# First attention: own values of the first key block as rounded pairs in three passes, own values of the second block in the bias row's buffer

## What was changed

The own values of the first key block, and the shared ones of that block, which lie beside them in the same projection, are kept as an F32R pair `v_front` of 640 columns; DVE writes HI and then LO for each half. The turned own probabilities of the first block become an F32R pair `pt_front`: ACT writes HI and copies the second block's to `pt_rear` in an instruction of its own, and DVE then writes LO (`turned_own_lo`), which raises the semaphore that `weigh_own` waits on. `weigh_own` multiplies the first block in three F32R passes and leaves the second block as it was. The second block's own values lie in `row`, the buffer of a bias row; the load of the row for the next feed-forward therefore waits until the first attention is over (X2) and not only until the first feed-forward is (X1). The weight loads behind it in the same queue wait with it.

```diff
--- before.py
+++ after.py
@@ -171,10 +171,12 @@
             with ExitStack() as s:
 
                 qk = [sb(s, f"qk{i}", [P, 6, SEQ], F32R) for i in (HI, LO)]
-                lvv = sb(s, "lvv", [P, 2, GH * HD])
-                vs = [sb(s, f"vs{i}", [P, 2, HD], F32R) for i in (HI, LO)]
+                v_front = [sb(s, f"v_front{i}", [P, LVW], F32R) for i in (HI, LO)]
+                v_rear = row
+                vs_rear = [sb(s, f"vs_rear{i}", [P, HD], F32R) for i in (HI, LO)]
                 pt_pair = [sb(s, f"pt_pair{i}", [P, 2, 3, P], F32R) for i in (HI, LO)]
-                pt_own = sb(s, "pt_own", [P, 3 * P])
+                pt_front = [sb(s, f"pt_front{i}", [P, 2 * P], F32R) for i in (HI, LO)]
+                pt_rear = sb(s, "pt_rear", [P, P])
                 o_pair = [sb(s, f"o_pair{i}", [P, 2, SEQ], F32R) for i in (HI, LO)]
                 o_own = [sb(s, f"o_own{i}", [P, 2, SEQ], F32R) for i in (HI, LO)]
                 lqT = [sb(s, f"lqT{i}", [P, TOKENS], F32R) for i in (HI, LO)]
@@ -905,6 +907,7 @@
         a_turned = sem("a_turned")
         a_v_hi = sem("a_v_hi")
         a_pt_own = sem("a_pt_own")
+        a_own_pt_hi = sem("a_own_pt_hi")
         a_pt_hi = sem("a_pt_hi")
         a_pt_lo = sem("a_pt_lo")
         a_pv_own = sem("a_pv_own")
@@ -945,7 +948,7 @@
 
             def values_before(self):
 
-                return 2 * (self.g * BATCH + self.batch)
+                return 3 * (self.g * BATCH + self.batch)
 
             def paired(self):
 
@@ -1123,9 +1126,9 @@
                 pe.wait_ge(a_pt_lo, before.number() + 1)
                 pe.wait_ge(a_own_lo, before.number() + 1)
                 to = bank[OB][:, :].rearrange("p (e q) -> p e q", e=2)
-                product(to, lambda p: vs[p][:, 0, :],
+                product(to, lambda p: v_front[p][:, GH * HD:LVW],
                         lambda p: pt_pair[p][:, :, 0:2, :].rearrange("p e b q -> p e (b q)"), True, False)
-                product(to[:, :, P:SEQ], lambda p: vs[p][:, 1, :],
+                product(to[:, :, P:SEQ], lambda p: vs_rear[p][:, :],
                         lambda p: pt_pair[p][:, :, 2, :], False, True).then_inc(a_pv_pair, 1)
 
             def weigh_own():
@@ -1138,9 +1141,9 @@
                 else:
                     pe.wait_ge(a_own_lo, before.number() + 1)
 
-                nc.tensor.matmul(bank[OB][:, 0:SEQ], lvv[:, 0, col:col + P], pt_own[:, 0:2 * P],
-                                 start=True, stop=False)
-                nc.tensor.matmul(bank[OB][:, P:SEQ], lvv[:, 1, col:col + P], pt_own[:, 2 * P:3 * P],
+                product(bank[OB][:, 0:SEQ], lambda p: v_front[p][:, col:col + P],
+                        lambda p: pt_front[p][:, :], True, False)
+                nc.tensor.matmul(bank[OB][:, P:SEQ], v_rear[:, col:col + P], pt_rear[:, :],
                                  start=False, stop=True).then_inc(a_pv_own, 1)
 
             def output(k, done):
@@ -1273,7 +1276,8 @@
 
             def turned_own():
                 act.wait_ge(a_turned, before.inst(1)[0] + 1)
-                nc.scalar.copy(pt_own[:, :], bank[PT][:, 0:3 * P]).then_inc(a_pt_own, 1)
+                nc.scalar.copy(pt_front[HI][:, :], bank[PT][:, 0:2 * P])
+                nc.scalar.copy(pt_rear[:, :], bank[PT][:, 2 * P:3 * P]).then_inc(a_own_pt_hi, 1)
 
             def pair_hi():
                 act.wait_ge(a_pv_pair, before.pair() + 1)
@@ -1403,6 +1407,11 @@
                 nc.vector.tensor_tensor(lo, bank[PT][:, 0:3 * P], hi.bitcast(F32),
                                         ALU.subtract).then_inc(a_pt_lo, 1)
 
+            def turned_own_lo():
+                dve.wait_ge(a_own_pt_hi, before.number() + 1)
+                nc.vector.tensor_tensor(pt_front[LO][:, :], bank[PT][:, 0:2 * P], pt_front[HI][:, :].bitcast(F32),
+                                        ALU.subtract).then_inc(a_pt_own, 1)
+
             def pair_lo():
                 dve.wait_ge(a_pair_hi, before.pair() + 1)
                 hi, lo = [o_pair[i][:, :, :].rearrange("p e q -> p (e q)") for i in (HI, LO)]
@@ -1419,16 +1428,23 @@
                 tt, half = divmod(i, 2)
                 f, fs = st.fill(i)
                 dve.wait_ge(a_proj, f + 1)
-                if half == 0:
-                    nc.vector.tensor_copy(lvv[:, tt, 0:HALF], bank[fs][:, 0:HALF]).then_inc(a_proj_free, 1)
-                    return
                 own = GH * HD - HALF
-                shared = bank[fs][:, own:HALF]
-                nc.vector.tensor_copy(vs[HI][:, tt, :], shared).then_inc(a_v_hi, 1)
-                nc.vector.tensor_copy(lvv[:, tt, HALF:GH * HD], bank[fs][:, 0:own])
-                dve.wait_ge(a_v_hi, st.values_before() + tt + 1)
-                nc.vector.tensor_tensor(vs[LO][:, tt, :], shared, vs[HI][:, tt, :].bitcast(F32),
-                                        ALU.subtract).then_inc(a_proj_free, 1)
+                if tt == 0:
+                    cols = slice(half * HALF, (half + 1) * HALF)
+                    hi, lo = [v_front[p][:, cols] for p in (HI, LO)]
+                    nc.vector.tensor_copy(hi, bank[fs][:, 0:HALF]).then_inc(a_v_hi, 1)
+                    dve.wait_ge(a_v_hi, st.values_before() + half + 1)
+                    nc.vector.tensor_tensor(lo, bank[fs][:, 0:HALF], hi.bitcast(F32),
+                                            ALU.subtract).then_inc(a_proj_free, 1)
+                elif half == 0:
+                    nc.vector.tensor_copy(v_rear[:, 0:HALF], bank[fs][:, 0:HALF]).then_inc(a_proj_free, 1)
+                else:
+                    shared = bank[fs][:, own:HALF]
+                    nc.vector.tensor_copy(vs_rear[HI][:, :], shared).then_inc(a_v_hi, 1)
+                    nc.vector.tensor_copy(v_rear[:, HALF:GH * HD], bank[fs][:, 0:own])
+                    dve.wait_ge(a_v_hi, st.values_before() + 3)
+                    nc.vector.tensor_tensor(vs_rear[LO][:, :], shared, vs_rear[HI][:, :].bitcast(F32),
+                                            ALU.subtract).then_inc(a_proj_free, 1)
 
             turn_of = None if st.last_group else st.g
             if lagging(st):
@@ -1450,6 +1466,8 @@
                 pair_lo()
             if st.heads:
                 inverses(1)
+            if lagging(st):
+                turned_own_lo()
             for t in next_applied(st):
                 ln_apply(dve, 16 + t, t % 2, x[:, t, :], normed[:, t, :])
             if st.key:
@@ -2135,7 +2153,7 @@
                     st_loop.load(sp, j, flat(W_A0 + len(BEFORE) + g * G_CHUNKS + j), g)
             for j in range(len(TAIL)):
                 st_tail.load(sp, j, flat(W_F1 - len(TAIL) + j))
-            sp.wait_ge(x_written, X1)
+            sp.wait_ge(x_written, X2)
             sp.dma_start(row[:, :], rows_in[0]).then_inc(row_loaded, 16)
             for j in range(F1_CHUNKS):
                 st_f1a.load(sp, j, flat(W_F1 + j))
```

## What the kernel has to compute

```python
q = (x @ w_q).reshape(bsz, q_len, H, HD).transpose(0, 2, 1, 3)      # H = 32, HD = 128
v = (x @ w_v).reshape(bsz, q_len, KVH, HD).transpose(0, 2, 1, 3)    # KVH = 8, shared by 4 heads
...
lv = (x @ w_lv).reshape(bsz, q_len, LH, HD).transpose(0, 2, 1, 3)   # a head's own values
...
attn = _causal_attn(q, k, v, SCALE)
lat = _causal_attn(q, lk, lv, SCALE)
...
return attn @ w_o + lat @ w_lo
```

## Baseline

| | before |
|---|---|
| time, median of 3 (lowest to highest) | 1792.02 us (1790.3 to 1793.99) |
| the profiled execution: time, span | 1789.53 us, 1787.7 us |
| PE matmul busy, share of the span | 1726.3 us, 97% |
| DVE busy | 1169.4 us, 65% |
| ACT busy | 1075.1 us, 60% |
| POOL busy | 916.4 us, 51% |
| DMA | 65.77 MB, mean 37 GB/s |

### One profiled run, no edit

The page is one execution under the profiler, slowest core; times in us unless marked ns, Lnnn a source line. Parts: engine busy times, 40 slices in busy tenths (PEclk is TensorE's granted clock), DMA queues, the critical chain, the costliest instruction groups (busy, mean ns, idle before and its releaser), DMA issues.

```text
span 1787.7 us, 32013 instructions
## 1 busy us (share of the span) xinstructions
PE 1726.3 (97%) x10988; PEld 1501.7 (84%) x10988; DVE 1169.4 (65%) x3498; ACT 1075.1 (60%) x3013; POOL 916.4 (51%) x1169
## 2 busy tenths in 40 slices
PE   7989999999999999999999999999999998899798
PEld 6788999998998999899899899989878776677567
DVE  6675566566557656755665665676566676888756
ACT  3356656566656666655665664666553264888964
POOL 4555545455544555554555554545532255877850
PEclk9999999999999999999999999999999999999999
DMA  4300011012001101200110110020021121000101
GB/s 145 110 24 13 15 58 42 1 42 61 13 19 54 42 1 48 65 1 19 56 40 1 60 54 1 19 72 24 1 65 54 42 59 48 2 2 2 42 7 48
DMA packets 35424, 65.77 MB, mean 37 GB/s; under 512 B 4032, under 2 KB 4672, under 8 KB 35264
## 3 DMA queue, kind: packets, MB, share of 16 engines
q1 hardware_dynamic: 35264, 63.73, 11.6%
HBM read 61.62 MB, written 2.10 MB: 36 GB/s over the span
## 4 chain that ended last, share of the span: by engine, by line
PE 69%; ACT 11%; DVE 10%; issue 6%; POOL 3%; DMA 1%; SPq 0%; DVEq 0%; POOLq 0%; ACTq 0%
PE bank L367 57%; PE bank L1118 4%; ACT s L1264 2%; PE bank L1141 2%; PE bank L1752 2%; ACT W L263 1%; PE bank L1143 1%; DVE h L765 1%; PE bank L1723 1%; DVE work L1376 1%; DVE W L269 1%; ACT s L1818 1%; DVE work L1367 1%; PE bank L1739 1%; ACT qk L1255 1%
## 5 line engine op out<-in xcount | busy, mean ns | idle before, releaser
L1505 POOL TENSOR_TENSOR qk<-work,qk 128x512 fp32r<-128x512 f32 (+1 forms) x160 | 188.7, 1179 | 474.8 <-ACT qk L1255 474.7
L1497 POOL TENSOR_TENSOR work<-work,table 128x512 f32<-128x512 f32 (+1 forms) x160 | 190.0, 1187 | 110.5 <-ACT work L1250 110.4
L1264 ACT ACTIVATE s<-s,neg_max 128x128 f32<-128x128 f32 (+1 forms) x512 | 228.0, 447 | 1.9 <-DVE neg_max L1390 1.9
L1271 ACT CAST pt_pair<-bank 128x384 fp32r<-128x384 f32 x128 | 61.8, 482 | 249.3 <-PE bank L1118 249.3
L367 PE MATMUL bank<-W,o_own 128*128 128x512 f32 x768 | 200.6, 396 | 0.0
L1255 ACT CAST qk<-work 128x512 fp32r<-128x512 f32 (+1 forms) x160 | 92.5, 578 | 178.9 <-DVE work L1376 178.9
L367 PE MATMUL bank<-W,xnA 128*128 128x320 f32 (+1 forms) x1056 | 195.5, 339 | 3.4 <-DVE xnA L352 2.6
L367 PE MATMUL bank<-W,o_pair 128*128 128x512 f32 x768 | 197.5, 399 | 0.0
L1367 DVE TENSOR_TENSOR work<-bank,table 128x512 f32<-128x512 f32 (+1 forms) x160 | 101.9, 637 | 130.6 <-ACT work L1250 128.7
L367 PEld LDWEIGHTS bank<-W,xnA 128*128 128x128 f32 x1056 | 166.1, 189 | 17.6 <-DVE xnA L352 3.7
L367 PE MATMUL bank<-qk 128*128 128x256 f32 (+1 forms) x768 | 166.1, 352 | 0.9 <-POOL qk L1505 0.9
(11 more groups left out here) (124 smaller groups left out, 3801.9 us busy)
## 6 DMA issues: line engine op xcount, KB each, us to landing
raw<-in_weights SPq DMA_DIRECT2D x215, 256.0 KB, 2.7
x<-in_x SPq DMA_DIRECT2D x8, 256.0 KB, 6.1
out<-x SPq DMA_DIRECT2D x8, 256.0 KB, 2.0
row<-in_bias_rows SPq DMA_DIRECT2D x5, 256.0 KB, 2.9
table<-in_constants SPq DMA_DIRECT2D x4, 240.0 KB, 3.2
b_qk<-in_bias_rows SPq DMA_DIRECT2D x1, 512.0 KB, 3.9
b_val<-in_bias_rows SPq DMA_DIRECT2D x1, 256.0 KB, 3.0
table<-in_constants SPq DMA_DIRECT2D x1, 66.0 KB, 2.5
```

The lines of the kernel that those rows point to most:

```text
L1264: last = nc.scalar.activation(s0[:, s, cols], s0[:, s, cols], ACT.Exp, bias=neg_max[:, s, qt:qt + 1], scale=-1.0, accum_out=row_sum[:, s, ...
L1271: nc.scalar.copy(pt_pair[HI][:, before.h % 2, :, :].rearrange("p b q -> p (b q)"), bank[PT][:, 0:3 * P]).then_inc(a_pt_hi, 1)
L1497: nc.gpsimd.tensor_tensor(work[:, s, cols], work[:, s, cols], table[:, T_SIN + cols.start:T_SIN + cols.stop], ALU.mult).then_inc(a_sin, 1)
L1505: nc.gpsimd.tensor_tensor(lo, work[:, 2 + s, st.columns(what)], hi.bitcast(F32), ALU.subtract).then_inc(a_rope_lo, 1)
```

## Expected

The prediction took PE to bound the first attention, busy nearly without a gap. From 1792 us it took 9 for the products, added 5 for waits and 0.5 for the stage's end: 1788 us rounded, range 1782 to 1796.

## Timing with the edit

The kernel now needs 0.58% more time.

The changed kernel takes 1802.5 us (median of 5, 1801.98 to 1804.08) against 1792.02 us (median of 5, 1790.3 to 1794.56): 10.5 us slower, ratio 1.0058 with a 95% interval of 1.0046 to 1.007. The forecast was 1788 us, in a range of 1782 to 1796 us. The profiled execution spans 1800.9 us.

A forecast was written before the change was run, and what follows sets the result against it.

The forecast's parts named there:

- The product itself: First attention, own product on PE: three F32R matmuls take 0.36 us where two plain F32 ones took 0.43, saving 0.07 us.
- this saving counts in every step: PE in the first attention: 0.07 us saved in each of 128 head-and-batch products, 9 us in all on PE's own path.
- The second copy on ScalarE: ACT makes two copies of the own probabilities instead of one of 0.46 us, an estimated 0.2 us more before the product.
- The one wait of 0.4 us: Own product in the fourth step of a group: PE waits some 0.4 us, as it began only 0.74 us after the copy.
- The 5 us: That wait plus a little more at the paired product behind it: 0.6 us a group, 5 us in all.
- In an ordinary step the product began 1.34 us after the copy, so nothing is lost: Own product of ordinary steps: operands need an estimated 1.07 us from the copy's start, within the 1.34 us there before.
- The rival that was named: Longer ACT and DVE queues cost 0.1 us in each of 128 steps: 13 us more, 1801 us; slower by over 0.2%: 0.22.
- The values' splitting: DVE splits the front values, an estimated 0.5 us more for each half, fitting while PE makes the next half.
- the later bias row: The bias row's later load should land before its first use; 0.5 us counted for the end of the stage.

## Review

### Why the prediction was wrong

**The main cause.** The change made the kernel 10.5 us slower because the new subtraction for the own probabilities' low part was put into VectorE's queue ahead of the key rotation. There it made the rotation, ScalarE's cast of the rotated key and all that ScalarE does behind it about 1.0 us late in two steps of each group of 16 (some 0.3 us in the two others that make keys), and the steps behind them paid for it. With this subtraction moved behind the key rotation, and nothing else changed, the kernel took 1792.85 us, a ratio of 1.0004 (0.9994 to 1.0013) to the kernel before, where the changed kernel has 1.0058. In the traces the move shortens a group of 16 steps from 155.69 to 154.08 us, against 154.37 us before the change.

**The product itself: right in the running stream, not behind a wait.** The prediction took 0.07 us off each own product by three rounded matmuls in place of two plain ones. The trace shows 0.35 us for 0.43, 0.08 us off, in eleven of the sixteen steps of a group. In the other five TensorE waits right before it, and there it takes 0.46 us, more than the 0.43 us of the old product in four of them.

**That this saving counts in every step: wrong.** The prediction multiplied it by 128 and got 9 us, since TensorE is busy nearly without a gap. It counts only where TensorE sets the pace. With the subtraction left out altogether, ten steps of a group were 0.74 us shorter than before (6 us in eight groups), while the other six were 0.44 us longer; the whole took 1789.65 us, a ratio of 0.9986 (0.9977 to 0.9996). The steps of a group are numbered 2 to 17, and the six are 3, 4 and 14 to 17. With ScalarE's copy made in one instruction as well, the six took 54.65 us, against 54.58 before the change: the product's saving gave nothing there. They wait for the chain through ScalarE and VectorE, and did so already before the change: cutting the own copy of the kernel before into two instructions cost 3.5 us (1796.41 against 1792.89 us), and only these six steps grew. Each of the six splits weights or follows a step that does. Steps 2, 11, 12 and 13 split weights too and are not among them, so that alone is not what sets the six apart, and no run shows what does.

**The second copy on ScalarE: the size too large, the place too narrow.** The prediction put 0.2 us on it, in the path to the product of one step. Behind it the next instruction starts only 0.05 us later than behind the single copy (0.41 us for 0.36), but it is paid in six steps of a group, 0.34 us a group or 2.7 us in all. The Trainium skill, "VectorE: DVE Perf Modes", section "The TRN2 errata", gives ScalarE 172 cycles at 1.2 GHz beside the elements of an instruction that reads PSUM. The durations agree with an estimate from these figures: 172 + 256 cycles are 0.36 us and the trace has 0.35 to 0.36, and 172 + 128 are 0.25 us and it has 0.26 to 0.27. The distance between starts is what the queue pays, and by it the second instruction adds 0.05 us, less than the 0.14 us of the estimate's fixed part.

**The one wait of 0.4 us, in what the prediction called the fourth step of a group (number 3): it came, and was not the cost.** The changed kernel waits there for 0.55 to 0.61 us. By the same reading steps 14 and 15 had to wait too, since their products had begun only 0.76 and 0.51 us behind the copy; the prediction did not look at them, and they waited 0.24 and some 0.58 us. But with the subtraction behind the key rotation the product of steps 3, 14 and 15 still starts 1.02 us behind the copy, and a group takes as long as without any subtraction (154.08 and 154.07 us). Steps 3 and 4 take 7.34 and 8.01 us with the wait and 6.91 and 8.44 us without: what is waited for at the own product is not waited for in the next step, and the two together take 15.35 us either way. The 5 us that the prediction counted for the wait and its sequel were put on the wrong mechanism.

**"In an ordinary step the product began 1.34 us after the copy, so nothing is lost": this step failed.** It compared the new path (1.02 us measured, 1.07 us forecast) with slack read from the trace before, as if the copy would stay where it was. In steps 7 and 11 the slack was even larger, 1.59 and 1.60 us. But the subtraction has two ends. It delays the product of its own step, which was counted, and what stands behind it in VectorE's queue, which was not. In step 6, counted from its own product, the key rotation started 0.69 us later and ran 0.31 us longer, the copy of step 7 moved from 5.33 to 6.32 us behind the product of step 6, the slack shrank from 1.59 to 0.6 us, and the path of 1.02 us no longer fitted. These steps and those behind them (7, 8, 11, 12) take 0.95 us more in a group than before, and 1.22 us more than with the subtraction behind the rotation.

**Displacement and wait, taken apart.** With the subtraction ahead of the rotation but not waited for by the product the kernel took 1796.08 us; with both it takes 1802.5; with neither 1789.65; with the wait alone (behind the rotation) 1792.85. By the traces, in a group of 16 steps: the wait alone costs 0.01 us over no subtraction, the displacement alone 0.66, both together 1.62. So about 5 us come from the displaced queue itself and 8 us from the two meeting. With the 6 us that the product saved in ten steps and the 3.5 us by which the other six were longer this comes to the measured 10.5 us. (In the kernel in which the product does not wait, the next use of the bank of turned probabilities still does, so the displacement alone may hold a little of that wait.) The times of the two kernels without displacement, 1792.85 and 1789.65 us, differ by 3.2 us where their traces differ by 0.2 us in the attention. A large part of that goes with TensorE's granted clock, whose mean over a run was 0.993 to 0.996 in the runs of the first and 0.995 to 0.997 in those of the second. Among runs with the same 0.995 or 0.996 the two are 1.0 us apart, 1791.8 and 1790.8 us in the mean of four and of five runs. What makes the rest stays open.

**The longer rotation.** It took 0.73 us instead of 0.42 where it started at 790.91, in the changed kernel, while GpSimd was at a multiplication from 790.75 to 791.36. Before, it started at 784.27, as an earlier multiplication of GpSimd was ending (783.79 to 784.41), and the next one, of 128 columns, which began at 784.43 behind the rotation, took 0.52 us instead of 0.40. The Trainium skill, "SBUF — State Buffer", section "Who interferes with whom", says that a VectorE instruction with two inputs in SBUF contends with a GpSimd instruction that reads SBUF, and that the order of issue decides which of the two is held up. The trace agrees: the rotation that began 0.16 us into a multiplication is the long one after the change, and the multiplication that began 0.16 us into the rotation is the long one before it. The rotation also met the last 0.14 us of the earlier multiplication then and was not longer for it; in both kernels it ends 0.28 us behind the end of the multiplication that was under way. No run moved one of the two alone, so what the 0.31 us cost of the 10.5 is not known.

**The rival that was named.** Small waits in most steps, 1801 us: the time was nearly that, by another way. The waits are 5 in 16 products and not small ones everywhere, and the largest part of the loss, 0.95 us a group in steps 7, 8, 11 and 12, comes from a displaced instruction that the rival does not speak of. That the number was close is luck.

**The values' splitting and the later bias row: right.** The steps in which VectorE splits the front values went from 13.96 to 13.87 us, the product's saving and nothing lost (the one of step 17 is among the six bound by the chain). The bias row's first use comes 11.11 us after the last own product, 11.10 us before the change.

### What to carry to other kernels

An instruction added to a queue has two costs: what waits for it, and what stands behind it. Slack read from the old trace may be set against the first only after the second has been followed through the next engine and into the next step. Look at what the engine did at the chosen place: here it was a 0.26 us wait that the key rotation could have filled, and the order of two VectorE instructions was worth 10 us of 1800. And a saving on the busiest engine counts only in the stretches where no chain through the others is the longer one; find those by the steps that grow when an off-path instruction is lengthened.

### What the runs showed that was not expected

ScalarE's own copy cut in two, with a second instruction of 0.26 us, moved what followed by 0.05 us only, as the one ahead of it became shorter and the two overlap. In the kernel before with its copy cut in two the copies start at 755.90 and 756.15 and the next instruction at 756.31 us; uncut, the copy starts at 753.19 and the next instruction at 753.55. On TensorE, three rounded matmuls of 256 columns that start after a wait take 0.46 us to the next product's start and not 0.35, in steps 3, 7, 11, 14 and 15 of every full group of the changed kernel. So a stall costs some 0.1 us more than it shows: a step with one of 0.34 us is 0.50 us longer than the same step without (7.34 against 6.84 us). With the subtraction left out, steps 3 and 15 have no wait that the profile shows, and their products still take 0.46 us; so a product can be slow in this way without a wait listed before it.

The granted clock differs from run to run, and the time with it, by more than some of these variants differ. The 24 runs of the kernel before in the first session had mean clocks of 0.994 to 0.999 and took 1789.39 to 1794.42 us, the shortest with the highest clock, so differences of 1 or 2 us between two medians are best read from traces of the stretch that was changed.
